# A two-layer graph kernel: node chunks scheduled from quad 208, and the last four node tiles cut into two chunks with buffers of their own

### What is the reference?

```python
h = lin1(x) * z                                    # per node: the table that the edges gather from
w = silu(edge_features @ W_fc1) @ W_fc2            # per edge
mid = segment_sum(messages(w, h[src], edge_attr_4), dst)   # per node, 384 floats
# layer 0
x = layernorm(x + c_s * sc(x) * z + c_x * lin2(mid) * z)
# layer 1
angle = 0.1 * (mid_s @ lin3) * z
x = layernorm(x + cos(angle) * sc(x) * z + sin(angle) * lin2(mid) * z)
...
dst = sort(floor(6250 * uniform(200000) ** 2))
```

### What does the change do?

The schedule of node chunks starts eight quads earlier, so that chunk 14 has all twelve hooks within the edges, and 15 quads are left from quad 376 on. The last four tiles become two chunks of two: PEN (tiles 45 and 46), whose loads are issued after quad 384 and whose work is placed in hooks of their own (`late`) and partly behind the edges (`last`), and END (tiles 47 and 48), of which all but the `acc` rows is loaded early. Both have chunk buffers of their own (PEN shares `mid` and `xt_v` with the main set, END has all its own, and `mid_t` is doubled for it). END's turned rows, linear results, turned outputs and table rows go to PSUM banks 0 to 5, which the edges no longer need. In layer 1 PEN is blended from SBUF and END straight from PSUM, without the copy back to PSUM. `due` gets one more column, for END's rows.

```diff
-NC = -(-TILES // CH)
+SETS = -(-TILES // CH)
+NC = 17
-FIRST = 18
+FIRST = 208
-LEFT = NQ - STEPS * (FIRST + LOOPED)
+LEFT = NQ - FIRST - STEPS * LOOPED
+LATE = 8
+PEN, END = LOOPED + 1, LOOPED + 2
...
-            steps_of(LOOPED, LEFT)
-
-        def chunks_left(hook):
-
-            for j in range(LEFT, STEPS):
-                hook(LOOPED, j)
-            for c in range(LOOPED + 1, NC + 1):
-                for j in range(STEPS):
-                    hook(c, j)
+            for j in range(LEFT):
+                step((FIRST + STEPS * LOOPED) // QT + j // QT, j % QT)
+                if j < STEPS:
+                    hook(LOOPED, j)
+                late(j)
...
+        def turn_bank(c, i):
+            return ps[:, i, :] if is_chunk(c, END) else ps_node
+
+        def lin_bank(c, i):
+            return ps[:, 2 + i, :] if is_chunk(c, END) else ps_node
...
+            def late(j):                      # SyncE
+                if j == LATE:
+                    loads(PEN, 2)
+                elif j == LATE + 1:
+                    load_x(END, 2)
+                elif l == 0 and j == LEFT - 1:
+                    turned_store(LOOPED, CH)
+
+            def last():
+                load_acc(END, 2)
+                if l == 0:
+                    table_store(LOOPED, CH)
+                    for c in (PEN, END):
+                        turned_store(c, 2)
+                        table_store(c, 2)
+                else:
+                    out_store(LOOPED, CH)
+                    out_store(PEN, 2)
+                    out_store(END, 2)
...
+            def late(j):                      # TensorE
+                if l == 0:
+                    if j == LATE + 1:
+                        pe.wait_ge(s.mid_in, IN_INC * (PEN + 1))
+                        pe.wait_ge(s.pre, at)
+                        turns(PEN, 0)
+                    elif j == LATE + 2:
+                        lin(PEN, 0)
+                    elif j == LATE + 3:
+                        pe.wait_ge(s.pre, at + 1)
+                        turns(PEN, 1)
+                    elif j == LATE + 4:
+                        lin(PEN, 1)
+                    elif j == LATE + 5:
+                        pe.wait_ge(s.pre, at + 2)
+                        xturn(LOOPED, CH)
+                    elif j == LATE + 6:
+                        rows(LOOPED, CH)
+                elif j == LATE + 5:
+                    pe.wait_ge(s.mid_in, IN_INC * (PEN + 1))
+                    pe.wait_ge(s.pre, at)
+                    turns(PEN, 0)
+                elif j == LATE + 6:
+                    lin(PEN, 0)
+
+            def last():
+                if l == 0:
+                    pe.wait_ge(s.tab, PEN)
+                    xturn(PEN, 2)
+                    rows(PEN, 2)
+                else:
+                    pe.wait_ge(s.lin_o, at + 1)
+                    turns(PEN, 1)
+                    lin(PEN, 1)
+                pe.wait_ge(s.end_in, IN_INC)
+                for i in range(2):
+                    turns(END, i)
+                for i in range(2):
+                    lin(END, i)
+                if l == 0:
+                    xturn(END, 2)
+                    rows(END, 2)
...
+            def last():                       # VectorE
+                if l == 0:
+                    for i in range(2):
+                        residual(END, i)
+                    mean(END, 2)
+                else:
+                    for c in (PEN, END):
+                        turns_of(c, 2)
+                        blended(c)
+                    finish(PEN, 2)
+                finish(END, 2)
```

More of the change, by code:

```diff
@@ L44, with first_tile, set_tiles, is_chunk @@
 CH = 3
-NC = -(-TILES // CH)
+SETS = -(-TILES // CH)
+NC = 17
 STEPS = 12
-FIRST = 18
+FIRST = 208
 LOOPED = 14
-LEFT = NQ - STEPS * (FIRST + LOOPED)
-KC = 5
+LEFT = NQ - FIRST - STEPS * LOOPED
+LATE = 8
+PEN, END = LOOPED + 1, LOOPED + 2
 BANK = 7
-assert ACC + S0 == 4 * P and 0 < LEFT <= STEPS and TRASH >= N and N + WIN < NPAD and HT <= P
-assert CH * (NC - 1) + 1 == TILES and NC == LOOPED + 3
+assert ACC + S0 == 4 * P and STEPS < LEFT and FIRST % QT == 0 and TRASH >= N and N + WIN < NPAD and HT <= P
+assert CH * (LOOPED + 1) + 4 == TILES and NC == END + 1 and CH * (SETS - 1) + 1 == TILES
 def tiles_of(c):
-    if not isinstance(c, int):
+    if not isinstance(c, int) or 0 <= c <= LOOPED:
         return CH
-    return max(0, min(CH, TILES - CH * c)) if c >= 0 else 0
+    return 2 if c in (PEN, END) else 0
+def first_tile(c):
+    return TILES - 2 if is_chunk(c, END) else CH * c
+def set_tiles(c):
+    return min(CH, TILES - CH * c)
+def is_chunk(c, *which):
+    return isinstance(c, int) and c in which
 def program(nc, t):
@@ L151, in program, with __init__, buffers @@
         n_ = [e[0]]
-        mid = carve(n_, [P, CH, 4 * P])
-        xt_v = carve(n_, [3 * V0, CH * P])
-        mid_t = carve(n_, [P, 4 * P])
+        mid_t = carve(n_, [P, 2, 4 * P])
         lin_o = carve(n_, [P, CH, 2 * FEAT + 1])
[L156 to L165, removed]
+        class NodeBuffers:
+            def __init__(self, n, loads):
+                if loads is None:
+                    self.mid = carve(n_, [P, n, 4 * P])
+                    self.xt_v = carve(n_, [3 * V0, n * P])
+                else:
+                    self.mid, self.xt_v = loads.mid, loads.xt_v
+                self.pre = carve(n_, [P, n, FEAT])
+                self.xn = carve(n_, [P, n, FEAT])
+                self.nx_a = carve(n_, [P, n * P])
+                self.nx_b = carve(n_, [n * V0, P])
+                self.xn_f = self.xn.rearrange("p i f -> p (i f)")
+                self.xn_a = self.xn_f[:, 0:n * P].rearrange("p (i f) -> p i f", f=P)
+                self.xn_b = self.xn_f[:, n * P:n * FEAT].rearrange("p (i f) -> p i f", f=V0)
+                self.tab = carve(n_, [P, n, FEAT])
+                self.squ = carve(n_, [P, n, FEAT])
+                self.st = carve(n_, [P, 16, n])
+        main_buffers = NodeBuffers(CH, None)
+        pen_buffers = NodeBuffers(2, main_buffers)
+        end_buffers = NodeBuffers(2, None)
+        def buffers(c):
+            return {PEN: pen_buffers, END: end_buffers}.get(c, main_buffers) if isinstance(c, int) else main_buffers
         g_ = [e[0]]
@@ L308, in program, with quads, steps_of, chunks_all @@
         v = nc.vector
-        def quads(eng, step, hook):
+        def quads(eng, step, hook, late):
             for j in range(QT):
                 step(0, j)
-            with eng.Fori(1, STEPS // QT * FIRST) as it:
+            with eng.Fori(1, FIRST // QT) as it:
                 for j in range(QT):
                     step(it, j)
-            def steps_of(c, n):
-                for j in range(n):
-                    step((c + FIRST) * (STEPS // QT) + j // QT, j % QT)
+            def steps_of(c):
+                for j in range(STEPS):
+                    step(FIRST // QT + c * (STEPS // QT) + j // QT, j % QT)
                     hook(c, j)
-            steps_of(0, STEPS)
+            steps_of(0)
             with eng.Fori(1, LOOPED) as c:
-                steps_of(c, STEPS)
-            steps_of(LOOPED, LEFT)
-        def chunks_left(hook):
-            for j in range(LEFT, STEPS):
-                hook(LOOPED, j)
-            for c in range(LOOPED + 1, NC + 1):
+                steps_of(c)
+            for j in range(LEFT):
[3 more added lines that the diff above has]
+                late(j)
+        def chunks_all(eng, hook, late, last):
+            for j in range(STEPS):
+                hook(0, j)
+            with eng.Fori(1, LOOPED) as c:
                 for j in range(STEPS):
                     hook(c, j)
-        def chunks_all(eng, hook):
-            for j in range(STEPS):
-                hook(0, j)
-            with eng.Fori(1, NC - 1) as c:
-                for j in range(STEPS):
-                    hook(c, j)
-            for c in range(NC - 1, NC + 1):
-                for j in range(STEPS):
-                    hook(c, j)
+            for j in range(LEFT):
+                if j < STEPS:
+                    hook(LOOPED, j)
+                late(j)
+            last()
         def act_setup(act):
@@ L533, in tab_pe @@
             pe.wait_ge(xb_loaded, 16 * (CH + 1))
-            for c in range(NC):
+            for c in range(SETS):
                 for n, (c0, c1) in enumerate(X_PARTS):
@@ L557, in tab_pool @@
         def tab_pool(pool):
-            for c in range(NC):
-                n = tiles_of(c)
+            for c in range(SETS):
+                n = set_tiles(c)
                 pool.wait_ge(tab_copied, c + 1)
@@ L564, in tab_pool, with edge_sp @@
             for b in range(TB):
-                pool.wait_ge(tab_stored[b], 16 * len(range(b, NC, TB)))
-        def edge_sp(sp, l, hook):
+                pool.wait_ge(tab_stored[b], 16 * len(range(b, SETS, TB)))
+        def edge_sp(sp, l, hook, late, last):
             s, nef = edges[l], layers[l]["nef"]
@@ L597, in step @@
```

(204 more changed lines are left out.)

178 lines of the change are left out of this document (97 added, 81 removed).

### What did one profiled run look like?

One profiled execution on the slowest core, in us unless ns is written; L12 is line 12 of the kernel. 1 busy time (PEld: TensorE's weight loads), 2 busy tenths in 40 slices (PEclk: granted clock), 3 DMA queues, 4 the chain that ended last, 5 costly groups with the idle time before them and its releaser, 6 DMA issues.

```text
span 4082.7 us, 132241 instructions
## 1 busy us (share of the span) xinstructions
PE 3425.8 (84%) x44688; PEld 2652.2 (65%) x44688; DVE 2534.6 (62%) x7140; ACT 955.6 (23%) x2805; POOL 2968.6 (73%) x3149
## 2 busy tenths in 40 slices
PE   6888888888899999999867777777777888888885
PEld 5666666666677777777645555555555666666664
DVE  4666665666666666666445656566565677767765
ACT  2222222222223233323221111111111222222222
POOL 4777777777777777777557777777777777777773
PEclk8999999999999999999889999989989899999997
DMA  6333333333343444444323333333333344343342
GB/s 189 88 88 88 87 88 87 88 87 88 88 112 107 118 119 111 111 118 115 96 72 86 86 85 87 86 86 86 86 86 87 108 110 107 100 110 106 101 109 68
DMA packets 323338, 400.72 MB, mean 98 GB/s; under 512 B 100507, under 2 KB 263855, under 8 KB 323007
## 3 DMA queue, kind: packets, MB, share of 16 engines
q0 software_dynamic: 151376, 260.30, 24.0%
q1 hardware_dynamic: 170992, 139.14, 11.9%
q10 hardware_dynamic: 894, 0.33, 0.0%
HBM read 315.02 MB, written 82.80 MB: 97 GB/s over the span
## 4 chain that ended last, share of the span: by engine, by line
POOL 42%; issue 26%; PE 21%; DMA 4%; DVE 4%; ACT 1%; POOLq 1%; ACTq 0%; DVEq 0%; SPq 0%
POOL work L613 42%; PE ps L680 8%; PE ps L641 4%; DMA work<-table,work 3%; PE ps L686 2%; PE ps L984 2%; PE ps L974 1%; PE ps L627 1%; PE ps L981 1%; PE ps L986 1%; DVE work L764 1%; DVE work L760 1%; DMA table<-work 1%; PE ps L629 1%; DVE work L785 1%
## 5 line engine op out<-in xcount | busy, mean ns | idle before, releaser
L613 POOL DMA_INDIRECT work<-table,work x3126 | 2955.1, 945 | 1018.4 <-issue 932.1
L680 PE MATMUL ps<-work 128*48 128x96 f32 (+3 forms) x31260 | 1570.1, 255 | 552.8 <-DVE work L764 543.5
L680 PEld LDWEIGHTS ps<-work 128*48 128x48 f32 x31260 | 1492.8, 130 | 756.4 <-issue 634.0
L785 DVE SCALAR_TENSOR_TENSOR work<-ps,dst_win,y_all 128x192 f32<-128x192 f32 x3126 | 1085.2, 410 | 406.2 <-PE ps L641 391.0
L641 PE MATMUL ps<-w2s,work 100*128 100x192 f32 (+1 forms) x6256 | 983.5, 349 | 1.1 <-ACT work L635 1.1
L641 PEld LDWEIGHTS ps<-w2s,work 100*128 100x128 f32 (+1 forms) x6256 | 756.4, 192 | 349.7 <-issue 346.0
L759 DVE TENSOR_TENSOR work<-ps,work 128x256 f32<-128x256 f32 (+1 forms) x782 | 329.7, 422 | 979.2 <-DMA work<-table,work 978.6
L724 ACT ACTIVATE work<-ps 128x224 f32<-128x224 f32 x782 | 278.7, 356 | 2045.1 <-PE ps L686 1979.2
L686 PE MATMUL ps<-work 112*48 112x224 f32 x3120 | 581.8, 373 | 0.0
L635 ACT ACTIVATE work<-ps 100x512 f32<-100x512 f32 (+1 forms) x782 | 382.2, 489 | 213.0 <-PE ps L627 179.2
L764 DVE TENSOR_TENSOR work<-ps,work 128x384 f32<-128x384 f32 (+1 forms) x782 | 428.6, 548 | 0.0
(11 more groups left out here) (114 smaller groups left out, 942.8 us busy)
## 6 DMA issues: line engine op xcount, KB each, us to landing
acc<-work SPq DMA_DIRECT2D x1564, 42.0 KB
work<-table,work POOLq DMA_INDIRECT x3126
work<-acc SPq DMA_DIRECT2D x32, 672.0 KB
attr_sb<-attr SPq DMA_DIRECT2D x392, 24.0 KB
attr_sb<-attr SPq DMA_DIRECT2D x392, 16.0 KB
table<-work POOLq DMA_DIRECT2D x16, 240.0 KB, 5.9
x_all<-x_rows SPq DMA_DIRECT2D x16, 240.0 KB
table<-work SPq DMA_DIRECT2D x16, 240.0 KB
```

What stands on the lines that cost most here:

```text
L613: pool.indirect_dma_start(gath[:, QT * j + q, :], None, table[l], bass.IndirectOffsetOnAxis(ap=src_i[:, j // 2, QT * (j % 2) + q:QT * (j % ...
L680: ins = nc.tensor.matmul(ps_acc[h * HALF:h * HALF + WIN, c:c + w], onehot[:, b, q, a * WIN:(a + 1) * WIN], m, start=q == 0 and c == 0, sto ...
L785: v.scalar_tensor_tensor(onehot[:, b, q, :].rearrange("p (a w) -> p a w", a=4), ps_iota[b].unsqueeze(1).to_broadcast([P, 4, WIN]), dst_win ...
```

### How long did it take before?

| | us |
|---|---|
| median of three runs (lowest to highest) | 4086.11 (4079.96 to 4089.49) |
| profiled execution: its time, its span | 4084.62, 4082.7 |
| PE busy (matmul) | 3425.8 (84%) |
| DVE busy | 2534.6 (62%) |
| ACT busy | 955.6 (23%) |
| POOL busy | 2968.6 (73%) |
| granted TensorE clock, mean | 0.943 of full speed |

### What was expected?

GpSimd's gathers set the pace within the edges; node work behind them is unhidden. Savings of 26 us in each layer, less 4 us for later last sums, net 48 us: 4038 us, range 4029 to 4050.

### Did it help?

Change in run time: -1.2%.

The kernel after took 4031.99 us (4029.17 to 4035.99, four runs) against 4083.35 us before (4079.96 to 4089.49, four runs): ratio 0.9876, 95% interval 0.9864 to 0.9888, some 51 us less. The profiled spans are 4028.4 and 4082.7 us, 54.3 us apart; busy times hardly moved (PE 3427.8 us against 3425.8, POOL 2969.1 against 2968.6). So the work is the same and lies elsewhere.

A forecast was written before the change was run, and what follows sets the result against it.

The forecast's parts named there:

- The main cause: Behind the last sum in both layers: node work there is not hidden, 48 us in layer 0 and 53 in layer 1.
- the hiding of work under the edges: Chunk 14 and most of the next two tiles move under the edges, leaving END: about 26 us saved per layer.
- END's load: After the last sum: last window written and loaded back, 6 us per layer; in layer 0 overlapped with PEN's last steps.
- Layer 0's tail: Last sum to last table store in layer 0: 21 to 22 us where 48 stood, about 26 saved.
- END's second tile: End of layer 0: some 5 us on top of a one-tile chain of 10.2 us; its linear step about 3 us.
- Layer 1's tail: Last sum to span's end: 6 us load, 14.6 one-tile chain, 6 to 7 other work; 27 where 53 stood.
- The last sum may come 1 to 3 us later in each layer: Last 15 quads carry more node work on TensorE and VectorE; 4 us in all taken off the saving.
- node work hidden there costs little: Within the edges GpSimd issues gathers back to back, hardly waiting for other engines, so added node work costs little.
- The other side: Slower outcome, chance 0.02: strongest ways were the flag taking the general path, or late hooks stalling gathers.
- The general path: Taken if the on-chip flag finds END's or chunk 14's rows not yet written at the earlier quads; no size given.
- The late hooks: Node steps placed late under the edges might stall the gathers over 25 us per layer, giving about 4095 us.

### Why was the prediction right, with several of its terms off?

The forecast was 4038 us (4029 to 4050) by 48 us saved; 4031.99 was measured, 51 us less than before.

**The main cause** is what it named: node work behind the last sum, in a stretch where no gather runs. The two tails (last sum to layer 1's first gather; last sum to the end) fell from 51.9 and 53.0 us to 24.2 and 22.7, 58.0 us together, while the spans fell by 54.3. What shortened them was mostly the new cut of the last four tiles into two chunks, with its early loads, and not the hiding of work under the edges, which the prediction put first. With the shift alone, the old cut kept, the kernel took 4074.11 us against 4090.14 before on the same chip, and tails and drains (last gather to last sum, with GpSimd's one long wait for a row copy) together gained 13.4 us of the 54.8. With the new cut, but PEN neither loaded nor computed before the last sum, they gained 19.9 more; with PEN's load early, another 17.6 (the time went from 0.9928 to 0.9877 of before); with PEN computed under the edges too, 3.9, which is hardly more than two executions of one program differ by. Two parts of the new cut were taken back singly from the kernel after: END in one shared PSUM bank added 7.5 us to the tails, and the two chunks of layer 1 in series 9.1. These parts are from different kernels and need not add up exactly; the new cut without the shift was not run, nor were END's own buffers and early loads taken back alone.

**How the cut works.** Chunk 15 before reached to row 6144, whose sums come with the last quads; its load waits for them, and stood open for 9.3 us once the shift had taken away the work that covered it. PEN ends at row 6016 and can be loaded after quad 384; END's load then runs beside PEN's steps. In layer 1 they cover it, and no load is in the chain that ends last; in layer 0 they don't, and TensorE still waits 3.1 us for it. The prediction had END's load overlapped with PEN's last steps, but counted the rest by tiles and didn't say that the old cut would leave a load open.

**Layer 0's tail**, counted from the last sum to the last table store's start, was forecast at 21 to 22 us where 48 stood, and measured 20.5 (2022.36 to 2042.87): a saving of 27.7 us for 26 forecast. (From that store to layer 1's first gather 3.6 us pass, before and after.) It came out by two misses that nearly cancel. END's load was put at 6 us, and END's turns began 8.0 us after the last sum. 1.2 us of that is ScalarE, which in program order first finished PEN's statistics with a table load of 1.28 us before it copied out the last window. The Trainium skill, ScalarE: Activation LUTs, "What ACT_TABLE_LOAD costs", gives about 1283 ns for such a load and a drain of about 1380 ns beside it; the trace agrees on the load and shows no such drain: ScalarE's work before the load ends at 2022.09 us, the load starts at 2022.10, and the next activation at 2023.39. The other miss is END's second tile, put at 5 us on top of a one-tile chain of 10.2: from END's turns to the table store 12.5 us passed, 2.2 over one tile, since the two tiles run beside each other in the free banks. With END in one bank it was 17.6.

**Layer 1's tail** was forecast at 27 us and measured 22.7, a saving of 30.3 us for 26. The step that failed is adding END's load, turns and linear steps to the sines: they ran beside PEN's second tile, sine and blends, END's last matmul ending at 4017.5 us and its sine starting at 4017.70. Put in series, the tail became 31.8 us.

**"The last sum may come 1 to 3 us later in each layer"**, 4 us in all. Both layers fell outside: in layer 0 it came 6.0 us later (2022.36 against 2016.34), in layer 1, counted from its first gather, 2.3 us earlier (1959.2 against 1961.5). That the two come to 3.7 us later, near the 4 taken off, is luck. The earlier schedule takes chunk 14's steps out of the last quads and shortened the drains by 3.2 and 2.6 us when made alone. In layer 0 PEN's steps more than gave that back, and the step "node work hidden there costs little" failed: TensorE stood 3.9 us for PEN's load, then ran at a granted clock of 0.50, and GpSimd waited 3.15 us for a row copy that ScalarE made late. With PEN's steps one quad later, the clock stayed at 1.00 and the drain fell from 16.35 to 11.12 us, while the tail grew by 2.1; in time the two can't be told apart (0.9863 and 0.9876 of before). So computing PEN under the edges, which the prediction counted among the gains, paid 13.3 us in the tails and cost 9.7 in layer 0's drain; in time the kernel with PEN computed behind the edges had the same ratio to before, 0.9877 against 0.9876.

**The other side.** The general path wasn't taken; the traces show the gathers of the edge path in both layers. The late hooks did stall the gathers, in layer 0, by 3.15 us (6.43 and 6.88 us in two other traces) and not by over 25. The price set on that stall, about 4095 us, is too high by the prediction's own terms: 4086 us less the 52 saved in the tails plus two stalls of 25 is 4084, and 4095 takes two of some 30.

### What carries over to other kernels?

Work behind the last item of a paced stretch is worth nearly its full length (58.0 us less of it made this span 54.3 us shorter), but moving it forward pays only as far as the loads it was covering stay covered: cut the last pieces where their inputs are complete early, so that one piece's load runs under the other's work. A step hooked into a busy engine's program is cheap only if its inputs have landed when the engine gets there: with a wait of 3.9 us for them, the stretch from the last gather to the last sum was 5.2 us longer than with the steps one quad later, of which 2.1 came back behind the sum. Look at program order on a side engine too: here the copy that the next load hangs on came 1.2 us late, behind statistics with a table load; no run swapped these two alone.

### What did the runs show of the hardware that was not expected?

- A wait of 3.9 us on TensorE was followed by 4.9 us at a granted clock of 0.50, the lower of its two levels, and 4.5 us at 0.58. In that quad the weights' matmuls (L656, L670) and the first sums (L709) took 1.96, 2.86 and 3.06 us on the chain where 1.03, 1.50 and 1.73 are usual, 3.6 us more. The Trainium skill, TensorE: Matmul & The Clock Gate, "Part 1: The HAM clock gate", says that the gate halves the clock of an idle array; this trace agrees with its 0.50 behind the wait. Two more traces of the same layer 0 steps (END in one bank; layer 1's chunks in series) show it again: a wait of 3.6 us each, then at least 5 us at 0.50.
- The gathers' pace differed a little between jobs: 1.2501 us from one to the next in layer 0 before the change (1952.71 us over 1562 steps) and 1.2535 with PEN behind the edges (1957.97 us), 5 us in a layer. So small differences were read from tails and drains, and times only as ratios to the kernel before on the same chip. The drains are not fixed either: with one and the same layer 0 program, layer 0's was 16.35 us in one execution and 19.62 in another.
- PEN's four loads beside the gathers brought the DMA share to 0.95 at 245 GB/s, against 0.31 and 83 GB/s just before; their last one took 4.4 us from issue (1990.69) to TensorE's start (1995.11).
